# Laying out the scan's partitions as 32 channels by 4 states instead of 4 states by 32 channels

## The diff under test

The partitions hold 32 channels by 4 states: channel in the outer place, state in the inner one. The two kinds of loads get the broadcast dimension in the other place, and the two constants that depend on the layout, the sum over states and the table of `A`, are packed on the host to match. Nothing else differs; the DRAM buffers, the sizes of the loads and all instructions of the other engines are the same.

```diff
                     sp.dma_start(rep[load % 4].rearrange("p n l -> p (n l)"),
-                                 scan_dram[m, tile:tile + 1].rearrange("o d n l -> o d (n l)").to_broadcast([4, 32, 2 * HALF])
+                                 scan_dram[m, tile].rearrange("d n l -> d (n l)").unsqueeze(1).to_broadcast([32, 4, 2 * HALF])
                                  ).then_inc(rep_loaded[load % 4].sem, 16)
...
                         sp.dma_start(bc[load % 3][:, n, i, :],
-                                     bc_dram[m, first:first + 4].unsqueeze(1).to_broadcast([4, 32, HALF])
+                                     bc_dram[m, first:first + 4].unsqueeze(0).to_broadcast([32, 4, HALF])
                                      ).then_inc((b_loaded, c_loaded)[n][load % 3].sem, 16)
...
-    cols["sum_states"] = (part[:, None] % 32 == np.arange(32)[None, :]).astype(np.float32)
-    cols["a_log"] = a["L3_conv_A_log"].reshape(TILES, 32, QUADS, 4).transpose(3, 1, 0, 2)
+    cols["sum_states"] = (part[:, None] // 4 == np.arange(32)[None, :]).astype(np.float32)
+    cols["a_log"] = a["L3_conv_A_log"].reshape(TILES, 32, QUADS, 4).transpose(1, 3, 0, 2)
```

## The computation

```python
def step(h, inp):
    dt_t, b_t, c_t, x_t = inp
    dA = jnp.exp(dt_t[:, :, None] * A)
    h = dA * h + dt_t[:, :, None] * b_t[:, None, :] * x_t[:, :, None]
    y = jnp.einsum('bdn,bn->bd', h, c_t)
    return (h, y)
...
y = ys.transpose(1, 0, 2) + xin * D_skip
y = y * silu(z)
out = y @ W_out
```

## Where the time went without the edit

| profile of the kernel before | value |
|---|---|
| time of the profiled execution, span | 1209.48 us, 1207.7 us |
| TensorE matmul, weight load: busy | 844.8 us (70%), 402.7 us (33%) |
| VectorE, ScalarE, GpSimd: busy | 677.4 us (56%), 515.2 us (43%), 633.4 us (52%) |
| GpSimd busy from 1000 to 1095 us, from 1095 us to the end | 78.08 us, 93.25 us |
| products with B, products with C: count, mean | 128, 2365 ns; 128, 2351 ns |
| loads `arena<-scan_dram`, `arena<-bc_dram`: count, size | 64 of 512 KB; 64 of 256 KB |
| stores `scan_dram<-dt`: count, size, from issue to landing | 8 of 512 KB, 2.7 us |
| chain that ended last: share of DMA | 5% (3% `bc_dram`, 1% `scan_dram` loads) |

### One profiled run, no edit

The page is one execution under the profiler, slowest core; times in us unless marked ns, Lnnn a source line. Parts: engine busy times, 40 slices in busy tenths (PEclk is TensorE's granted clock), DMA queues, the critical chain, the costliest instruction groups (busy, mean ns, idle before and its releaser), DMA issues.

```text
span 1207.7 us, 13921 instructions
## 1 busy us (share of the span) xinstructions
PE 844.8 (70%) x4956; PEld 402.7 (33%) x4960; DVE 677.4 (56%) x879; ACT 515.2 (43%) x869; POOL 633.4 (52%) x347
## 2 busy tenths in 40 slices
PE   6999998888877868688786888886767531341222
PEld 2665653444334433243343433342422100100000
DVE  3454432444695556764576676676665574475453
ACT  2355334443553446443443355443743542352221
POOL 1000000004586455456466455557697776899796
PEclk8799896776886978767676877678867655665556
DMA  4000000012112201022011201022112102212210
GB/s 170 1 2 1 1 18 1 3 56 104 48 41 87 105 27 53 3 103 81 31 43 65 96 24 65 7 80 104 52 73 104 69 30 92 91 72 91 101 61 9
DMA packets 23860, 68.42 MB, mean 57 GB/s; under 512 B 1136, under 2 KB 1136, under 8 KB 23664
## 3 DMA queue, kind: packets, MB, share of 16 engines
q1 hardware_dynamic: 23792, 67.52, 15.0%
HBM read 56.51 MB, written 11.01 MB: 56 GB/s over the span
## 4 chain that ended last, share of the span: by engine, by line
PE 32%; DVE 16%; issue 10%; ACT 7%; POOL 6%; DMA 5%; SPq 1%; POOLq 0%; DVEq 0%; ACTq 0%
PE acc L806 6%; DVE state L1082 5%; PE score L769 5%; PE score L790 4%; PE y_acc L910 4%; POOL state L521 4%; DMA arena<-bc_dram 3%; PE g_bank L850 2%; DVE mx L962 2%; POOL inp L508 2%; DVE g_bank L1042 2%; PE g_bank L877 2%; PE g_bank L882 1%; DMA arena<-scan_dram 1%; ACT decay L713 1%
## 5 line engine op out<-in xcount | busy, mean ns | idle before, releaser
L521 POOL TENSOR_TENSOR state<-state,arena 128x1024 f32<-128x1024 f32 x128 | 300.9, 2351 | 123.6 <-DVE state L1082 118.4
L508 POOL TENSOR_TENSOR inp<-arena 128x1024 f32<-128x1024 f32 x128 | 302.7, 2365 | 85.6 <-DMA arena<-scan_dram 38.7
L769 PE MATMUL score<-k_sb,q_sb 32*128 32x512 f32 x444 | 254.4, 763 | 24.4 <-ACT probs L595 24.2
L713 ACT ACTIVATE decay<-arena,minus_a 128x512 f32<-128x512 f32 x256 | 175.1, 688 | 206.2 <-DVE state L1082 142.1
L962 DVE TENSOR_REDUCE mx<-score 128x1 f32<-128x512 f32 x222 | 147.4, 681 | 195.7 <-PE score L769 177.2
L790 PE MATMUL score<-q_sb,k_sb 32*128 32x256 f32 x924 | 240.1, 437 | 0.0
L595 ACT ACTIVATE probs<-score 128x512 f32<-128x512 f32 x231 | 131.3, 592 | 179.9 <-PE score L790 179.4
L910 PE MATMUL y_acc<-state,par 128*32 128x512 f32 x512 | 90.1, 839 | 143.4 <-POOL state L521 143.4
L1082 DVE TENSOR_TENSOR_SCAN state<-decay,inp 128x512 f32<-128x512 f32 x128 | 152.7, 1210 | 60.4 <-POOL inp L508 43.5
L1082 DVE TENSOR_TENSOR_SCAN state<-decay,carry,inp 128x512 f32<-128x512 f32 x128 | 159.7, 1271 | 47.5 <-POOL inp L508 33.3
L790 PEld LDWEIGHTS score<-q_sb,k_sb 32*128 32x128 f32 x924 | 176.5, 221 | 20.8 <-issue 2.0
(11 more groups left out here) (146 smaller groups left out, 901.2 us busy)
## 6 DMA issues: line engine op xcount, KB each, us to landing
arena<-scan_dram SPq DMA_DIRECT2D x64, 512.0 KB
arena<-bc_dram SPq DMA_DIRECT2D x64, 256.0 KB
scan_dram<-dt SPq DMA_DIRECT2D x8, 512.0 KB, 2.7
scan_dram<-dtx SPq DMA_DIRECT2D x8, 512.0 KB, 2.7
arena<-raw_dram SPq DMA_DIRECT2D x1, 2880.0 KB, 13.5
x_in<-x_dram SPq DMA_DIRECT2D x4, 512.0 KB, 5.3
out_dram<-y_out SPq DMA_DIRECT2D x8, 256.0 KB, 3.0
par<-pack_dram SPq DMA_DIRECT2D x1, 847.5 KB, 7.1
```

Of the source, the lines that this page charges most:

```text
L508: pool.tensor_tensor(inp[:, (turn * UNITS_B + n) % 3, :, :], rep[tile % 4][:, 1, :].unsqueeze(1).to_broadcast([128, 2, HALF]), bc[slot][:, ...
L521: pool.tensor_tensor(states, states, bc[slot][:, 1, :, :], ALU.mult).then_inc(weighted_ready.sem, 1)
L713: act.activation(decay[:, i, :], rep[tile % 4][:, 0, :], ACT.Exp, scale=minus_a[:, at:at + 1]).then_inc(decay_ready.sem, 1)
L769: pe.matmul(bank, queries[head, at:at + 128], keys[head, half(kh)], start=True, stop=True).then_inc(mx_scored.sem, 1)
```

## A guess before measuring

GpSimd was taken to set the pace in the last two turns, TensorE's attention and GpSimd to share the path before. 22 (turn 7) + 10 (turn 6) + 8 (turns 0 to 5) = 40 us; 1207 - 40 = 1167, said as 1170, between 1146 and 1192.

## Measured

The kernel now needs 3.5% less time.

The changed kernel takes 1174.03 us, the median of four runs (1160.29 to 1179.41), beside 1212.22 us of the kernel before in its four runs (1205.9 to 1217.39). The profiled execution took 1179.41 us, the longest of the four, at a mean granted clock of 0.736; places and waits are read from it. The ratio is 0.9649, with a 95% interval from 0.9538 to 0.9761: faster by 3.5%.

What follows compares the result with a forecast made beforehand.

Steps and rivals of the forecast that it cites:

- the loads ran on four engines: Turn-start fetches: each load runs as if on about four DMA engines, as many as its outer rows, at about 23 GB/s each.
- the bursts would shrink from about 30 us to about 8: Turn-start loads: with 32 outer rows all sixteen engines share each load, so a burst of about 30 us takes about 8.
- turn 7 would give 22 us: Turn 7: of two path waits for tiles, 10.6 and 18.0 us, about 6 of 28.6 remain, so 22 us are won.
- turn 6 would give 10 us of GpSimd's 13.8 us of waits: Turn 6: GpSimd's waits for tiles, 8.27 and 5.55 us, give back some 10 of 13.8 us.
- turns 0 to 5 would give only some 8 us: Turn 0's 16.4 us wait and turns 1 to 5: TensorE goes on meanwhile, so only some 8 us from all.
- a lower clock of a denser TensorE: Whole kernel: a denser TensorE may be granted a lower clock, so 1170 us was forecast instead of 1167.
- sixteen engines reading the same few rows would get in each other's way: Bursts grow by about a quarter, turns 0, 6 and 7 lose some 15 us: 1222 us; slower by over 1%, chance 0.05.

## Review

### Why the sum was about right and its largest term wrong

**The main cause.** The scan runs in eight turns, and each starts with a burst of twelve loads (`arena` in the profile) that GpSimd's products with B (`inp`, L508) wait for. The change lets sixteen DMA engines share each of these loads instead of four, so the tiles come sooner: the products with B waited 85.6 us in all before and 12.7 us after, and the kernel went from 1212.22 to 1174.03 us. That the number of engines brings the gain is shown from both sides, by cutting the loads to other counts of outer rows, the steps of the outermost dimension of a load's source (4 before the change, 32 after). In the old layout, loads cut so that each has 32 outer rows took the kernel to 1176.18 us (ratio 0.9727), and loads cut to 2 outer rows took it to 1462.85 us. In the new layout, loads cut to two of 16 rows kept the gain (1168.87 us, ratio 0.9646), and loads cut to 25, 3 and 4 rows lost nearly two thirds of it (1194.27 us, ratio 0.9872). The DMA share is the mean busy share of the core's sixteen DMA engines. The last column is the span from the first load of turn 6 to the end in the profiled execution, where GpSimd sets the pace:

| outer rows per load, layout | DMA share of a burst | GB/s | idle before the products with B, us | time, us | turns 6 and 7, us |
|---|---|---|---|---|---|
| 2, old | 0.13 | 51 | 510.0 | 1462.85 | 306.9 |
| 4, old (before) | 0.25 | 95 | 85.6 | 1212.22 | 200.7 |
| 25 + 3 + 4, new | 0.32 | 122 | 63.6 | 1194.27 | 194.3 |
| 25 + 7, new | 0.38 | 139 | 45.9 | 1177.22 | 188.6 |
| 32, old, one load per state | 0.70 | 186 | 23.0 | 1176.18 | 183.0 |
| 16 + 16, new | 0.93 | 246 | 15.2 | 1168.87 | 179.6 |
| 32, new (after) | 0.87 | 321 | 12.7 | 1174.03 | 179.9 |

Turns 6 and 7 follow the waits line by line, but for the last two, which are alike. The times of the last four kernels lie too close together to be ordered (the intervals of their ratios overlap). In the runs of the cut loads the kernel before took 1208.29 and 1208.65 us.

The counts of packets under 512 bytes agree: 1136, 1136, 2160, 2160, 8816, 4720 and 2672, each being 624 plus 128 times the engines of a load, summed over its parts (2 + 2, 4, 5 + 3 + 4, 5 + 7, four times 16, 16 + 16, 16). The Trainium skill, page "DMA: Bandwidth & Descriptors", section "Why a DMA increments its semaphore by 16 and not by 1", states the rule: the engines of a load are the largest number up to 16 that divides the slowest dimension of both sides, and each of them ends with a write to the semaphore. The packet counts of all seven kernels agree with it, those of the loads of 25 rows (5 engines), 7 rows and 3 rows too, though these numbers don't divide sixteen.

**That the loads ran on four engines, and that the bursts would shrink from about 30 us to about 8, was right.** The issues of turn 6's burst held the queue from 1007 to 1040 us before, and from 997.7 to 1005.8 us after; its DMA share went from 0.25 to 0.87. In turn 7 the burst took 12.4 us, as the queue had to wait for free buffers.

**That turn 7 would give 22 us was the step that failed: it gave 7.0.** The 22 us were read from the chain of waits, which has two loads of 10.6 and 18.0 us in turn 7, with 6 us taken off as what remains. But while the chain stood in those loads, GpSimd, the engine that sets the pace there, was still working off units whose tiles it had. Its own waits in that turn, before its products with B, were these of the kernel before (start, duration, engine, line, operation, and in brackets the idle time before and what ended it):

```profile
1111.81 2.34 POOL L508 TENSOR_TENSOR inp<-arena 128x1024 f32<-128x1024 f32 x1 [2.13 <-issue]
...
1122.41 2.34 POOL L508 TENSOR_TENSOR inp<-arena 128x1024 f32<-128x1024 f32 x1 [5.71 <-DMA arena<-scan_dram]
...
1132.35 2.34 POOL L508 TENSOR_TENSOR inp<-arena 128x1024 f32<-128x1024 f32 x1 [0.31 <-DMA arena<-scan_dram]
...
1137.55 2.34 POOL L508 TENSOR_TENSOR inp<-arena 128x1024 f32<-128x1024 f32 x1 [0.56 <-issue]
```

That is 8.7 us, all of which are gone after the change, also the two for which the profile names no releaser. The turn got 7.0 us shorter (109.8 to 102.8 us). Most of the difference to 8.7 is in the last four matmuls: they took 2.0 us before, at a granted clock of 1.00 (the 2.4 GHz level), and 3.7 us after, at 0.53 (nearly all at the 1.2 GHz level); just ahead of them TensorE summed states at 0.56 before and at 0.50 after. This isn't tied to the new layout: with the new loads cut into two of 16 rows these matmuls took 2.0 us, and in the old layout with one load per state 3.7.

**That turn 6 would give 10 us of GpSimd's 13.8 us of waits was too careful.** For 8.27 us of these waits the profile of before names no load, only "issue"; they were gone with the rest. After the change GpSimd's products with B are idle 0.33 us there at the turn's start, and that for VectorE, and the turn got 13.8 us shorter: here the engine that sets the pace was idle, and the whole wait came back.

**That turns 0 to 5 would give only some 8 us, since TensorE goes on meanwhile, came near, in part by luck:** 6.8 + 0.2 - 0.3 + 0.0 + 7.7 - 4.2 = 10.2 us. Turn 2 fits the reason given: before, GpSimd waited there 6.45 and 5.56 us for tiles, but TensorE was busy 35.14 us of the 36 us from 520 us on, and the turn stayed at 131 us without these waits. In turn 4, where TensorE was busy 27.85 us of 37, 7.7 us came back. So the products with B wait 72.9 us less over the whole kernel, and the time falls by 30 us between the profiled executions and by 38 between the medians. But in the profiled executions with cut loads, turns 0 to 5 gave 10.5 us (16 + 16 rows), 14.9 (25 + 3 + 4), 22.3 (25 + 7) and 23.6 (32 rows in the old layout, one load per state), which is not the order of the rates. Turn 5 took 112.5 us after the change and with 16 + 16 rows, 108.3 before, and 103.5 to 106.5 with the other three cuts. What moves these turns was not tried and stays open.

**That the total came so near is luck.** From the forecast 1170 us the measured 1174.03 us differ by 4; the gain forecast was 37 us, that of the medians is 38, and that of the two profiled executions 30. Turn 7 gave 15 us less than forecast, turn 6 and turns 0 to 5 gave 6 us more, and the median of the four runs is 5.4 us shorter than the profiled execution after the change, from which these terms are read. Another 3 us were set aside for a lower clock of a denser TensorE, a term that no run shows: the four runs after the change were granted 0.736 to 0.754 in the mean, and the twenty of the kernel before that were taken with the cut loads 0.727 to 0.751.

**That sixteen engines reading the same few rows would get in each other's way, the way to a slower kernel, didn't happen:** the bursts of turns 0 and 6 run at above 320 GB/s, more than three times the rate before, and that of turn 7 at 275. An estimate from share and rate gives 20 to 23 GB/s per busy engine (325 / (1.01 x 16) to 321 / (0.87 x 16)), beside 24 before (95 / (0.25 x 16)).

### What to carry to other kernels

Look at the DMA share of a burst of loads, not at the share over the span: here 0.25 of sixteen engines, while loads were queued, said that four were in use, and the mean of 15% over the span didn't. Give each load an outermost dimension that is a multiple of sixteen on both sides, as the loads of 16 and 32 rows had here, above all in broadcasts, where the dimension of stride zero is easily put first. What faster loads are worth is the idle time of the engine that sets the pace in that stretch; a long transfer in the chain of waits can lie over work that this engine does anyway.

### What the runs showed of the hardware that was not expected

- Cutting a load into two of 16 rows kept the engines busy (0.93) at a lower rate (246 instead of 321 GB/s), without costing time here (1168.87 beside 1174.03 us); one load per state in the old layout, four times as many loads, ran at 0.65 to 0.70 and 186 GB/s. What the engines did in the difference was not looked into.
- A fifth of the way in rate was worth more than half of the gain: from 95 to 139 GB/s the kernel went from a ratio of 1 to 0.9759, and from 139 to 321 GB/s to 0.9649. In turns 6 and 7 alone, 12.1 of 20.8 us came with the first step.
